# A loop of two rounds on five engines, written out as 35 iterations

## What was changed

The hardware loop is dropped. A Python loop calls the same function for all 35 iterations, -1 to 33, with integers as batch numbers, so that every wait is on a constant, addresses in DRAM are constants, and no engine branches. Since the batch number is never a `Batch` object any more, `wait_alone` adds no empty instruction. The operations, their order on each engine and the semaphore values stay the same.

```diff
--- before.py
+++ after.py
@@ -282,12 +282,7 @@
 
         def schedule(eng, iteration):
 
-            for t in (-1, 0, 1):
-                iteration(t, t % 2)
-            with eng.Fori(2, NB - 3, 2) as t:
-                iteration(Batch(t), 0)
-                iteration(Batch(t, 1), 1)
-            for t in (NB - 2, NB - 1, NB, NB + 1):
+            for t in range(-1, NB + 2):
                 iteration(t, t % 2)
 
         def score_unit(t, slot):
```

## The program it belongs to

```python
h = jnp.take(weight, idx, axis=0)                       # [32, 512, 256]
h = h + attention(layernorm(h))                         # below
h = h + ffn(layernorm(h))

def attention(x):
    q, k, v = split(einsum('btc,fc->btf', x, W_attn))   # 16 heads of 16
    scores = einsum('bhqd,bhkd->bhqk', q, k) / 4 + slope[h] * (key - query), causal
    y = einsum('bhqk,bhkd->bhqd', softmax(scores), v)
    return einsum('bto,co->btc', y, W_proj)

def ffn(x):
    h = relu(einsum('bsd,fd->bsf', x, quantize(W1)) + b1)
    return einsum('bsf,df->bsd', h, quantize(W2)) + b2
```

## The kernel as it stood

| | |
|---|---|
| median of 3 runs | 2258.69 us (2254.09 to 2260.74) |
| the profiled execution | 2261.39 us, span 2259.6 us |
| TensorE matmul busy | 2049.8 us, 91% |
| VectorE, ScalarE, GpSimd busy | 75%, 61%, 58% |
| chain of waits: "issue" | 10% of the span |
| instructions on record | 60344 |
| instruction queues | q8 2.54 MB, q14 2.04 MB |

### Profiler output for the unedited kernel

One profiled execution on the slowest core, in us unless ns is written; L12 is line 12 of the kernel. 1 busy time (PEld: TensorE's weight loads), 2 busy tenths in 40 slices (PEclk: granted clock), 3 DMA queues, 4 the chain that ended last, 5 costly groups with the idle time before them and its releaser, 6 DMA issues.

```text
span 2259.6 us, 60344 instructions
## 1 busy us (share of the span) xinstructions
PE 2049.8 (91%) x16562; PEld 1421.0 (63%) x16562; DVE 1705.0 (75%) x5864; ACT 1387.5 (61%) x2753; POOL 1316.4 (58%) x2189
## 2 busy tenths in 40 slices
PE   2689998999899999999999999999989989999986
PEld 2346666666666666666667666666666656666655
DVE  5678887868788777877878778787878878787761
ACT  0356665666666566666657666666666656676663
POOL 2246665656666565665656666565666556566553
PEclk9899999999999999999999999999999999999998
DMA  3233333322333232333333233332323323233310
GB/s 94 80 84 89 95 106 84 94 73 85 93 106 98 80 96 74 92 94 100 89 86 85 81 94 106 87 97 79 85 81 106 103 77 94 74 92 94 96 41 26
DMA packets 190312, 197.18 MB, mean 87 GB/s; under 512 B 44058, under 2 KB 165018, under 8 KB 189850
## 3 DMA queue, kind: packets, MB, share of 16 engines
q1 hardware_dynamic: 183764, 175.81, 27.5%
q0 software_dynamic: 6144, 16.79, 2.7%
HBM read 37.85 MB, written 17.83 MB: 25 GB/s over the span
## 4 chain that ended last, share of the span: by engine, by line
PE 57%; DVE 13%; issue 10%; SPq 7%; POOL 6%; ACT 4%; DMA 3%; DVEq 0%; POOLq 0%; ACTq 0%
PE pv_bank L882 11%; PE st_bank L841 9%; PE s_bank L864 8%; PE acc_bank L970 8%; PE ffn_bank L950 8%; SPq L315 6%; PE front_bank L899 5%; DVE s_bank L598 5%; PE front_bank L909 4%; PE front_bank L890 2%; POOL h_lo L445 2%; DVE xn L619 2%; DMA q_aug<-m_parts 2%; POOL prob L432 1%; DVE m_rest L632 1%
## 5 line engine op out<-in xcount | busy, mean ns | idle before, releaser
L598 DVE CUSTOM_DVE_ANT_0 s_bank<-s_bank,mask 128x512 f32<-128x512 f32 (+3 forms) x2048 | 963.5, 513 | 211.5 <-PE s_bank L864 203.7
L520 ACT ACTIVATE prob<-st_bank 128x512 f32<-128x512 f32 x1280 | 739.0, 597 | 299.0 <-PE st_bank L841 288.8
L432 POOL TENSOR_SCALAR_AFFINE_SELECT prob<-prob 128x256 f32<-128x256 f32 (+1 forms) x1280 | 453.4, 364 | 564.9 <-ACT prob L520 561.1
L841 PE MATMUL st_bank<-q_aug,k_aug 112*128 112x128 bf16 (+3 forms) x3584 | 514.9, 249 | 52.3 <-issue 35.0
L864 PE MATMUL s_bank<-k_aug,q_aug 102*128 102x512 bf16 (+3 forms) x2048 | 501.7, 307 | 66.1 <-DVE row_max L598 61.0
L841 PEld LDWEIGHTS st_bank<-q_aug,k_aug 112*128 112x128 bf16 (+1 forms) x3584 | 234.6, 99 | 283.6 <-issue 128.0
L445 POOL TENSOR_TENSOR h_lo<-h_full,h_hi 128x512 fp32r<-128x512 f32 x256 | 328.4, 1283 | 124.3 <-ACT h_hi L576 123.3
L882 PE MATMUL pv_bank<-prob,v_aug 128*32 128x512 f32 (+3 forms) x4096 | 367.3, 455 | 6.2 <-POOL prob L432 5.6
L950 PE MATMUL ffn_bank<-x2T_hi,w1T 128*128 128x256 f32 x1024 | 283.3, 309 | 2.7 <-ACT h_full L572 2.0
L598 DVE DVE_READ_ACCUMULATOR2_ANT row_max<- 128x1 f32 x2048 | 284.9, 139 | 0.7
L572 ACT ACTIVATE h_full<-ffn_bank,b_col 128x256 f32<-128x256 f32 x512 | 215.4, 474 | 106.6 <-PE ffn_bank L950 104.7
(11 more groups left out here) (113 smaller groups left out, 2916.3 us busy)
## 6 DMA issues: line engine op xcount, KB each, us to landing
q_aug<-parts SPq DMA_DIRECT2D x384, 128.0 KB, 2.5
k_aug<-parts SPq DMA_DIRECT2D x384, 128.0 KB, 2.4
res<-emb SPq DMA_DIRECT2D x32, 512.0 KB, 5.0
yT<-y_raw SPq DMA_DIRECT2D x128, 128.0 KB
inv_denom<-inv_scratch SPq DMA_DIRECT2D x64, 256.0 KB
out<-res SPq DMA_DIRECT2D x32, 512.0 KB, 3.0
emb<-table,ids POOLq DMA_INDIRECT x128, 2.9
q_aug<-m_parts SPq DMA_DIRECT2D x128, 12.0 KB
```

The lines of the kernel that those rows point to most:

```text
L432: pool.affine_select(out=v, in_=v, compare_op=ALU.is_ge, fill=0.0, base=0, pattern=pat, channel_multiplier=-1).then_inc(zero_done, 1)
L520: act.activation(prob[:, m, :], st_bank[n % 2][:], ACT.Exp).then_inc(exp_done, 1)
L598: ins = dve.tensor_tensor_reduce(bank_cols, bank_cols, mask[:, T - w:T], 1.0, MASKED, ALU.add, ALU.max, row_max[:, g % 2, GH * h + qb:GH * ...
L841: ins = pe.matmul(st_bank[n % 2][:, col + a - q0:col + z - q0], k_aug[0:rows, par, GH * g + h, q0:q0 + P], q_aug[0:rows, par, GH * g + h, ...
```

## Timing with the edit

Faster: a run takes 2.9% less time than it did.

| | before | after |
|---|---|---|
| median, us | 2256.39 (2248.27 to 2260.74) | 2188.7 (2183.52 to 2196.83) |
| ratio | 1 | 0.9707, 95% interval 0.9665 to 0.975 |

The account below looks back on a forecast made before the run. TensorE was taken to bound the loop, busy 61.80 of 63.45 us per iteration. From 2258.7 us, 51 us for jumps and 3 us for constant waits were subtracted: about 2205 us, range 2165 to 2238.

Parts of the forecast that it names:

- That the jump stops TensorE: Ahead of an iteration's first matmul: TensorE stood idle 13 times, 35.0 us in all, once per jump back, no semaphore ending it.
- The prediction's second cost of a stop: Behind each TensorE stop: granted clock 0.66 for some 5 us, costing about 1.7 us more.
- That the other engines' jumps cost nothing: At the loop's back edge, removed on every engine: only TensorE's stop was discussed; the other engines' jumps got no figure.
- The jump term of 51 us: In the 13 rounds ending in a jump: 70.6 us each falls to 66.7 us, 13 x 3.9 = 51 us gained.
- the notion that long and short rounds would go on taking turns: In the former loop's rounds: waits alternate even where nothing jumps, so jump rounds fall only to 66.7 us, not 63.45.
- The term of 3 us for constant waits: In every round's waits: constants add only a few microseconds, 3 us, as the round ahead of the loop is no shorter.

## Afterwards

### Why the time came out as forecast, and the terms did not

Writing the loop out made the kernel 67.7 us faster (2256.39 to 2188.7 us, ratio 0.9707), inside the forecast range of 2165 to 2238 us around 2205 us. The main cause is TensorE's own loop: with TensorE alone written out the kernel took 2220.0 us (ratio 0.9831), 38 us of 66, and what that loop costs is its jump at the end of each pass. The second, nearly as large, is what the other engines' sequencers did in every round: with them alone written out it was 28 us. By the runs:

| part of the loop | worth | shown by |
|---|---|---|
| TensorE's jumps, 12 of 13, the other engines written out | 38 us (±9) | TensorE looping alone: body of 2 rounds 0.9874, body of 14 rounds 0.9705 |
| all engines' jumps, 12 of 13, everything else of the loop kept | 21 us (±5) | all looping: body of 2 rounds 1, body of 14 rounds 0.9908 |
| TensorE's register arithmetic, the other engines written out | nothing measured (0 ±12) | TensorE looping alone with one jump 0.9705, no loop at all 0.9707 |
| empty instructions behind separate waits | 21 us (±11) | written out with them 0.98, without 0.9707 |
| register arithmetic of the other four | 14 us (±8) | they alone loop with one jump 0.986, written out with empties 0.98 |
| jumps of the other four, TensorE written out | nothing measured (-7 ±8) | they alone loop: 13 jumps 0.9831, one jump 0.986 |

The rows are no sum: what the jumps are worth depends on what else is left of the loop.

**That the jump stops TensorE was right, and is shown.** Before, TensorE stood 13 times, 35.0 us in all, ahead of the first matmul of a round, with no semaphore to wait for, and its branch is recorded with 3.3 to 4.2 us in these places. After the change none of this is left. With TensorE alone looping and one jump instead of 13, one stop of 2.5 us was left and 38 us were gained.

The prediction's second cost of a stop, a granted clock of 0.66 for some 5 us behind it at about 1.7 us each, is borne out too. In the 27 rounds of the former loop the same 13,934 matmuls kept TensorE busy for 1701.92 us before and 1676.47 us after, 25.4 us less; if all of it is the stops' doing, that is 2.0 us for each of 13.

The Trainium skill, in "Runtime: NRT & Kernel Launch", section "Instruction fetch mechanics", says that a taken branch whose target lies outside the window of loaded instructions has to fetch it before anything runs, and that straight code is fetched ahead. The trace agrees: 3.3 to 4.2 us on TensorE for a jump back over some 2,257 instructions, 0.083 us for the last branch, which is not taken, and no such stop of TensorE in 35 rounds of straight code. SyncE, whose two rounds are 206 instructions, needed 0.3 us for its jump, and 2.6 us when its body of 14 rounds held 1,382; the rule would have it so.

In "Advanced Engine Details and Errata", section "Control Flow Timing", the Trainium skill gives about 108 ns for a compare-and-branch. That is near the 83 ns of the branch not taken here; it is no price for a loop, since TensorE's taken jumps cost 3.2 us each.

**That the other engines' jumps cost nothing** had been left out of the sum without a word. With TensorE written out it holds: 13 jumps of the other four or one made no difference that can be told. Beside a TensorE that jumps it was not tested. There their sequencers stop for 2.4 to 3.7 us on ScalarE and VectorE near the time when TensorE stops, and writing the four out shortened the rounds with a jump from 70.5 to 68.1 us on average and left the others at 63.5 us; how much of that was their jumps stays open.

**The jump term of 51 us was of the right size at most, and its working does not hold.** It priced a jump at 3.9 us, from rounds of 70.6 us that were to fall to 66.7 us, over 13 jumps. Measured, 12 jumps of TensorE gave 38 us with the other engines written out, 3.2 us each, which for 13 makes 41 us (±10) and just reaches 51; with the rest of the loop kept, one jump of all engines instead of 13 gave 21 us (±5). The 66.7 us came from two single rounds, the one ahead of the loop and the one that leaves it (66.47 and 67.04 us), and from the notion that long and short rounds would go on taking turns. They do not: after the change rounds of either kind take 64.0 and 64.2 us on average, while the round ahead of the loop still takes 66.67 us. So the rounds that ended in a jump fell by 6.5 us each and not by 3.9, and a part of that was not the jump's but the other engines'.

**The term of 3 us for constant waits was far too small, and this is the step that failed.** The reasoning was that the round ahead of the loop has constant waits already and is no shorter. One round in the start-up can't show a cost of about 1 us per round. With the four other engines written out and TensorE looping as before, the kernel took 2227.5 us (ratio 0.9874): 28 us (±7), with TensorE's 13 stops still there. With no loop anywhere, the empty instructions alone cost 21 us (±11). They let a wait end ahead of the operation instead of in it: VectorE started 147 ns after the end of TensorE's scores with them, 38 ns without. VectorE sat idle for such scores 7 to 8 times in a round, and TensorE waits for VectorE's maxima in turn. At 109 ns, 7.4 times in each of 27 rounds, that would be 22 us, an estimate that fits the 21 us measured; that each delay reaches TensorE in full is not shown, as TensorE's wait for the maxima itself grew by 10.8 us (54.8 to 65.6).

The two errors have opposite signs: -51 forecast against about -41 or less, and -3 against -28 to -35. That the total was closer to the mark than its parts is luck.

**What stays open.** With all five engines jumping once but computing their waits, only 21 us were gained (2232.8 us, ratio 0.9908), less than the 38 us for TensorE's jumps alone. Taking TensorE's loop away there as well leaves 2226.1 us (0.986), 11 us better (±8), of which the one jump can explain 3 us. So TensorE's register arithmetic may cost something when the other engines are slow too, though none was measured when they were not; or a stop of TensorE costs less where slower engines use it to catch up. The runs do not tell these apart. Which of the four engines' arithmetic makes up the 14 us was not taken apart either. A loop without the empty instructions on VectorE and GpSimd was not tried.

### What to carry to other kernels

Look for idle time of the bounding engine that no semaphore ends and that comes once in a pass of a loop: here it was the jump, 3.2 us each, and with the other engines written out a longer body cured it as well as no loop did. Price a per-round cost from many rounds in steady state, and never from the first or last one. And where two engines hand a buffer back and forth, let the operation itself wait: an instruction put in between for the wait cost 0.1 us in each turn.

### What had not been expected of the hardware

A jump's price was not one number. TensorE's was 3.3 to 4.2 us by its record, SyncE's 0.3 us with a short body and 2.6 us with a long one.

How low the clock went behind a stop differed. The granted clock was 0.66 of full speed in the 5 us after a stop in the kernel before, and 0.50 in the 5 us after the only stop with one jump, which is the lower of the two levels, 1.2 GHz. Ahead of it TensorE had stood idle for 2.5 us.

35 rounds of straight code gave TensorE no stop like the jump's, and moved 3.17 MB of instructions where the loop of two rounds had moved 4.58 MB.
